# A causal pipeline that enters one cross step sooner, with its PSUM banks laid out anew

## The chip, the cores and the metric

One core of a Trainium2 chip runs the whole kernel. Its engines work side by side, each through its own list of instructions in order: PE (TensorE, matmuls and transposes), DVE (VectorE, reductions and elementwise work on PSUM and SBUF), ACT (ScalarE, exponentials and copies), POOL (GpSimd, elementwise work on SBUF) and SP (SyncE, which issues DMAs). They meet by semaphores. The metric is the device time of one execution in microseconds (us), the median over the runs.

## The reference, cut to what matters

The input x has 16 batches of 128 tokens by 256 channels. Two gated attention blocks follow each other, each on the layer norm of its input, each added to it:

```
x = x + tanh(g_xattn) * xattn(layernorm(x), ctx, mask)        # cross attention
x = x + tanh(g_ffn)   * ffn(layernorm(x), W_gate, W_qkv)      # causal attention

xattn: target and source are [128 channels, 256 positions]; q, k, v = W @ . + b
       16 heads of 8 channels, scores [256, 256] per head, masked softmax over the source, times v

ffn:   gating = softmax(x @ W_gate.T); idx = argmax(gating)          # one of 16 heads for each token
       q, k, v = split(x @ W_qkv.T), 16 heads of 16 channels
       k_shared, v_shared = k, gate * v of the token's chosen head   # one key and one value for all heads
       causal softmax(q k_shared / 4) v_shared over 128 tokens
```

All is float32 in the reference; the kernel forms the scores from bf16 pieces of q and k (three levels, six products of levels).

## The kernel before, in words

The kernel treats the 16 batches in two pipelines. In the cross step s (function `cross_step` of each engine; s runs from -4 to 17), PE makes the scores for the row maxima of batch s+1, head by head (`max_scores`, L614), DVE reduces each head's bank of 512 scores (L1094), PE makes the scores again with the maxima taken off (`exp_scores`, L640, eleven heads behind), ACT takes the exponential (L905), and PE multiplies with the values (`value_product`, L648). Outputs of batch s-2 are turned (`turn_outputs`, L665), normed on DVE, turned back and added to x (L1142, semaphore `x_updated`). The last cross maxima, those of batch 15, fall in step 14; the steps 15 to 17 only empty the pipeline.

In the causal step s (function `causal_step`; s runs from -3 to 16) four batches are under way. For batch s+3: layer norm on DVE, a turn of x on PE (`f_turn_x`, L742) and an ACT copy to `xnT`, projection to the gate and to q (`f_project_gq`, L756), then copies of q into three levels and a round trip through DRAM on SP, which lays the levels out as a stack. Also for batch s+3, at the step's end, the projection to k and v (`f_project_kv`, L749). For batch s+2: DVE chooses the head (`choose_head`, L1146), selects and sums k and v of that head (L1259, L1265), lays the key out in levels (`lay_out_k`, L1158), and PE turns the key rows (`f_turn_k`, L769), which ACT copies to `kf_stack`. For batch s+1: the score maxima in four banks of four heads each (`f_max_scores` on PE, L775; DVE reduction L1198; `split_max`, L1025; `f_turn_max`, L795). For batch s: scores with the maxima off (`f_exp_scores`, L800), exponentials (L960), the causal mask on POOL (L545), the product with the values (`f_value_product`, L808). For batch s-1: the outputs turned (`f_turn_outputs`, L815), normed (`finish`, L1172), added on POOL and stored.

The order of work is written out by hand: each engine runs its list. The first four causal steps stand inside cross steps: `JOIN = B + 1` puts the causal step s into the cross step s + 17, so -3 to 0 into the steps 14 to 17. Inside a cross step the place is a head: PE and ACT call the causal step after head 11, DVE after head 12, but the step -3 stands after head 15 on all three. SP and POOL call it at the end of the cross step's list. The causal steps 1 to 16 then run alone, one after the other. No engine leaves its causal step before it is through with it.

PSUM has eight banks. The cross maxima use banks 0, 5 (A) and 6 (B) in turn, the exponent scores 2 and 3, the values 4, projections and the turned maxima 7 (C), the outputs 1 (D). The causal steps use banks 0 and D for the score maxima, B for the turned x and the turned outputs, A for k and v, C for the gate and q. Because they use A and B, PE waits ahead of the step -3 until all 256 cross maxima are taken.

Of the kernel before, what the change touches and what calls it, by code (L numbers as in the profile page):

```python
# [97 lines left out]
def flamingo_kernel(nc, x, ctx_in, mask, g_xattn, g_ffn, Wq, bq, Wk, bk, Wv, bv, W_gate, W_qkv, out):  # L98
# [20 lines left out]
    with ExitStack() as stack:  # L119
# [10 lines left out]
        bank_max_f = [0, BANK_D]  # L130
# [63 lines left out]
        xnT = sb("xnT", [P, PT, T])  # L194
# [57 lines left out]

        def schedule(cross_step, causal_step):
# [5 lines left out]
        def entering(s):  # L259
            return [s + 4] if live(s + 4) else []  # L260

        JOIN = B + 1
        JOIN_HEAD = 11

        def joins(s, h, place):

            return s.c - JOIN >= -3 and h == (place if s.c - JOIN > -3 or place < JOIN_HEAD else H - 1)

# [30 lines left out]
        def _(sp):  # L301
# [86 lines left out]
            def cross_step(s):  # L388
                if s.c < -1:
                    load_inputs(s + 6)  # L390
                    write_levels(s + 4)
                    load_stack(s + 4)
                if s.c >= 0:
                    load_max(s)
                    write_levels(s + 3)
                if s.c >= -1:
                    load_inputs(s + 6)
                if s.c >= 0:
                    load_stack(s + 3)
# [3 lines left out]
                if joins(s, 0, 0):  # L403
                    causal_step(Batch(s.c - JOIN))

# [47 lines left out]
        def _(pool):  # L453
# [51 lines left out]
            def cross_step(s):  # L505
                if s.c == -4:
                    fill_values(0, 2)
                    for b in [Batch(0)] + moments_due(s):
                        inverse_std(rstd[:, b.slot(RING), :], S["norm_stats"], S["rstd_ready"], b)
                if s.c in (-2, -1):  # L510
                    fill_values(2 * (s.c + 3), 2 * (s.c + 4))
                if s.c == -1:
                    fill_causal()
                for new in entering(s):
                    levels = qk_levels[:, new.slot()]
                    pool.wait_ge(S["qk_copied"], new.times(2, 2))
# [18 lines left out]
                if joins(s, 0, 0):  # L535
                    causal_step(Batch(s.c - JOIN))
# [34 lines left out]
        def _(pe):  # L571
# [50 lines left out]
            def turn_max(b):  # L622
# [4 lines left out]
                if b.c == B - 1:  # L627
                    pe.wait_ge(S["f_q_copied"], 1)
# [72 lines left out]
            def cross_step(s):  # L701
# [3 lines left out]
                for h in range(H):  # L705
# [32 lines left out]
                    if joins(s, h, JOIN_HEAD):  # L738
                        causal_step(Batch(s.c - JOIN))


            def f_turn_x(b):  # L742

                pe.wait_ge(S["f_xn"], b.times(1, 1))
                for c in range(PT):
                    last = nc.tensor.transpose(psum[:, BANK_B, c * T:(c + 1) * T], xn_f[:, c * P:(c + 1) * P], ident[:, :])
                last.then_inc(S["f_xnT_mm"], 1)

            def f_project_kv(b):  # L749

                reached(pe, S["f_selected"], b, 1)
                for c in range(PT):
                    last = mm(psum[:, BANK_A, :], xnT[:, c, :], wfT[:, c, C:3 * C], start=(c == 0), stop=(c == PT - 1))  # L753
                last.then_inc(S["f_kv_mm"], 1)

            def f_project_gq(b):  # L756

                pe.wait_ge(S["f_xnT"], b.times(1, 1))
                if b.c < 2:
                    pe.wait_ge(S["maxT_copied"], B - 1 + b.c)  # L760
                for c in range(PT):
                    mm(psum[:, BANK_C, PT * T:PT * T + H], xnT[:, c, :], wgT[:, c, :], start=(c == 0), stop=(c == PT - 1))
                for t in range(PT):
                    for c in range(PT):
                        last = mm(psum[:, BANK_C, t * T:(t + 1) * T], wfT[:, c, t * P:(t + 1) * P], xnT[:, c, :],
# [3 lines left out]
            def f_turn_k(b):  # L769

                pe.wait_ge(S["f_kT_in"], b.times(1, 1))
                nc.tensor.transpose(psum[0:ROWS, bank_max_f[0], 0:T // 2].bitcast(BF16), kf_rows[:, :],
                                    ident_bf[:, :]).then_inc(S["f_kT_mm"], 1)

            def f_max_scores(b, n):  # L775
                if n == 0:
                    pe.wait_ge(S["f_kT"], b.times(1, 1))
                    pe.wait_ge(f_stack_in[b.slot()], b.uses(len(Q_RUNS) * DMA, len(Q_RUNS) * DMA))
                if n == 1:
                    reached(pe, S["f_maxT_copied"], b, 1)  # L780
                    if b.c < 2:
                        pe.wait_ge(S["x_updated"], B - 1 + b.c)
# [25 lines left out]
            def f_value_product(b):  # L808
                pe.wait_ge(S["f_masked"], b.times(4, 4))
# [5 lines left out]
            def f_turn_outputs(b):  # L815
                pe.wait_ge(S["f_pv_copied"], b.times(1, 1))
                for j in range(GROUPS):
                    last = nc.tensor.transpose(psum[:, BANK_B, j * P:(j + 1) * P], pvf_out[:, j * T:(j + 1) * T],
# [3 lines left out]
            def causal_step(s):  # L822
                before, nxt, nxt2, new = s + -1, s + 1, s + 2, s + 3
                if s.c == -3:
                    pe.wait_ge(S["causal_ready"], 1)
                    pe.wait_ge(S["max_taken"], H * B)
                for n in range(4):
                    if live(s):
                        f_exp_scores(s, n)
                    if live(nxt):  # L830
                        f_max_scores(nxt, n)
                    if n == 2 and live(new):
# [11 lines left out]
                if live(new):  # L844
                    f_project_kv(new)
# [7 lines left out]
        def _(act):  # L853
# [11 lines left out]
            def cross_step(s):  # L865
# [26 lines left out]
                for h in range(H):  # L892
# [49 lines left out]
                    if joins(s, h, JOIN_HEAD):  # L942
                        causal_step(Batch(s.c - JOIN))

            def causal_step(s):
# [7 lines left out]
                for n in range(4):  # L953
                    if n == 2 and live(new):
                        act.wait_ge(S["f_xnT_mm"], new.times(1, 1))
                        copy(xnT[:, :, :], psum[:, BANK_B, 0:PT * T].rearrange("p (c t) -> p c t", c=PT))\
# [30 lines left out]
                if live(nxt2):  # L987
                    act.wait_ge(S["f_kT_mm"], nxt2.times(1, 1))
                    copy(kf_stack[:, nxt2.slot(RING), :], psum[0:ROWS, bank_max_f[0], 0:T // 2].bitcast(BF16))\
# [6 lines left out]
        def _(dve):  # L996
# [73 lines left out]
            def cross_step(s):  # L1070
# [20 lines left out]
                for h in range(H):  # L1091
# [6 lines left out]
                    if joins(s, h, 12):  # L1098
# [73 lines left out]
            def finish(part, b, mark=None):  # L1172

                rows = psum[:, BANK_B, :].rearrange("p (j g x) -> p j g x", j=GROUPS, g=GROUPS)
# [16 lines left out]
            def causal_step(s):  # L1191
# [63 lines left out]
                if live(nxt2):  # L1255
# [3 lines left out]
                    v.tensor_tensor(kv_sel[:, :, :, :], psum[:, BANK_A, :].rearrange("p (k h d) -> p k h d", k=2, h=H),  # L1259
# [43 lines left out]
```

## Time and profile before

| What | Before |
|---|---|
| Median of 3 runs | 457.36 us (456.95 to 458.69) |
| Profiled execution: its own time | 457.47 us |
| Its span in the trace | 455.7 us |
| PE busy | 376.7 us (83%) |
| DVE busy | 362.8 us (80%) |
| ACT busy | 265.3 us (58%) |
| POOL busy | 171.2 us (38%) |

The span is what the trace covers; the rest of the execution's own time lies around it. A busy share is a mean over the whole span. It hides that the span has three parts with different limits: the cross steps with maxima up to about 261 us, the emptying of the cross pipeline with the first causal steps up to about 314 us, and the causal steps alone up to the end. So the rows are read by stretch, and within a stretch by the order on each engine. Granted clock 1.00 means that PE has its full clock, 0.50 half of it.

### The profile page before, as it was taken

The numbers are of one execution on the slowest core, as the hardware profiler recorded it, in microseconds if no ns is written. First come the engines' busy times: TensorE is split into PE (matmuls) and PEld (weight loads), VectorE is DVE, ScalarE is ACT, GpSimd is POOL, SyncE is SP. The second block draws the span as 40 slices with busy tenths as digits, with TensorE's granted clock in tenths as the row PEclk, the third lists the DMA queues.
The fourth block names the chain that finished last, engine by engine and source line by source line (L and its number), as shares of the span: only waits on it lengthen the run. The fifth ranks groups of instructions, "written<-read, shape, count | busy, mean of one in ns | idle before, by whom it ended". The sixth has DMA issues, their size and how long they took to land.

```text
span 455.7 us, 9312 instructions
## 1 busy us (share of the span) xinstructions
PE 376.7 (83%) x3206; PEld 174.8 (38%) x3206; DVE 362.8 (80%) x942; ACT 265.3 (58%) x620; POOL 171.2 (38%) x298
## 2 busy tenths in 40 slices
PE   4235689988899989988899889969998999899764
PEld 3112133433343343433433243335444554455231
DVE  4626788999889999989899914369999999999941
ACT  2230147788868877778788736635555555455432
POOL 2674441334413442233400011025555555555433
PEclk9999999999989999999999979999999999999965
DMA  3198865968645666555633001222223322323200
GB/s 107 45 178 178 165 166 145 212 138 181 160 105 134 158 155 161 139 121 122 148 103 54 4 19 37 53 55 52 68 66 95 96 69 68 80 79 100 68 24 23
DMA packets 62000, 47.06 MB, mean 103 GB/s; under 512 B 19992, under 2 KB 57322, under 8 KB 61954
## 3 DMA queue, kind: packets, MB, share of 16 engines
q1 hardware_dynamic: 61138, 46.08, 43.5%
q8 instruction: 26, 0.43, 0.4%
q10 hardware_dynamic: 816, 0.39, 0.3%
q14 instruction: 20, 0.16, 0.2%
HBM read 27.84 MB, written 17.92 MB: 100 GB/s over the span
## 4 chain that ended last, share of the span: by engine, by line
DVE 40%; PE 28%; ACT 11%; issue 9%; POOL 5%; DMA 5%; SPq 3%; POOLq 0%; DVEq 0%
DVE neg_max L1094 9%; DVE neg_max_f L1198 9%; PE psum L657 6%; ACT probs L905 6%; PE psum L616 5%; DMA xs<-in_x 3%; DVE kv_one L1265 3%; PE psum L642 2%; DVE kv_sel L1259 2%; POOL qk_rest L522 2%; PE psum L597 2%; POOL qk_f L518 2%; DVE kf_rows L1170 2%; PE psum L674 2%; DVE kf_rows L1169 2%
## 5 line engine op out<-in xcount | busy, mean ns | idle before, releaser
L1094 DVE TENSOR_REDUCE neg_max<-psum 128x2 f32<-128x512 f32 x256 | 166.5, 683 | 13.7 <-PE psum L616 10.9
L905 ACT ACTIVATE probs<-psum 128x512 f32<-128x512 f32 x256 | 144.5, 597 | 36.1 <-PE psum L642 34.3
L616 PE MATMUL psum<-stacks 54*128 54x256 bf16 x512 | 96.1, 290 | 24.4 <-ACT probs L905 10.3
L642 PE MATMUL psum<-stacks 57*128 57x256 bf16 x512 | 92.6, 279 | 0.7
L657 PE MATMUL psum<-probs,v_cols 128*32 128x256 f32 x1024 | 83.1, 397 | 1.5 <-ACT pv_out L855 0.4
L616 PEld LDWEIGHTS psum<-stacks 54*128 54x128 bf16 x512 | 33.4, 96 | 90.5 <-DVE neg_max L1094 53.6
L518 POOL TENSOR_TENSOR qk_f<-qk_raw,mask_all 128x512 f32<-128x512 f32 x16 | 20.5, 1282 | 88.7 <-ACT qk_raw L855 88.2
L1198 DVE TENSOR_REDUCE neg_max_f<-psum 128x4 f32<-128x512 f32 x64 | 43.6, 688 | 11.5 <-PE psum L789 11.5
L545 POOL TENSOR_SCALAR_AFFINE_SELECT probs_f<-probs_f 128x512 f32<-128x512 f32 x64 | 40.8, 649 | 23.2 <-ACT probs_f L960 20.4
L960 ACT ACTIVATE probs_f<-psum 128x512 f32<-128x512 f32 x64 | 36.2, 595 | 6.3 <-PE psum L804 6.0
L642 PEld LDWEIGHTS psum<-stacks 57*128 57x128 bf16 x512 | 31.2, 95 | 9.2 <-ACT probs L905 5.3
L465 POOL TENSOR_TENSOR rstd_f<-rstd_f,half_power 128x1 f32<-128x1 f32 x16 | 8.8, 551 | 66.7 <-DVE rstd_f L1044 66.7
L753 PE MATMUL psum<-wfT,xnT 128*128 128x512 f32 x64 | 32.6, 632 | 0.4 <-DVE kv_sel L1259 0.4
L657 PEld LDWEIGHTS psum<-probs,v_cols 128*32 128x32 f32 x1024 | 20.8, 108 | 29.5 <-issue 28.9
L855 ACT ACTIVATE qk_raw<-psum,bias_col 128x256 f32<-128x256 f32 x32 | 14.6, 473 | 30.0 <-PE psum L598 30.0
L522 POOL TENSOR_TENSOR qk_rest<-qk_f,qk_levels 128x512 f32<-128x512 f32 x16 | 18.5, 1159 | 31.2 <-ACT qk_levels L855 31.2
L804 PE MATMUL psum<-qf_stack,kf_stack 99*128 99x512 bf16 x64 | 26.0, 411 | 2.4 <-DMA qf_stack<-maxf_rows 1.6
L785 PE MATMUL psum<-causal_bf,ident_bf 128*128 128x512 bf16 x64 | 25.7, 402 | 2.5 <-ACT kf_stack L855 1.4
L597 PE MATMUL psum<-xn,wT 128*128 128x256 f32 x32 | 13.8, 518 | 15.3 <-DVE xn L1047 14.5
L789 PE MATMUL psum<-kf_stack,qf_stack 96*128 96x128 bf16 x256 | 25.8, 224 | 0.0
L789 PEld LDWEIGHTS psum<-kf_stack,qf_stack 96*128 96x128 bf16 x256 | 20.6, 101 | 10.8 <-issue 1.9
L1039 DVE BATCH_NORM_STATS2 stats<-xs 128x6 f32<-128x256 f32 x16 | 6.7, 417 | 22.6 <-DMA xs<-in_x 22.6
(130 smaller groups left out, 603.3 us busy)
## 6 DMA issues: line engine op xcount, KB each, us to landing
stacks<-pairs SPq DMA_DIRECT2D x32, 384.0 KB
pairs<-qk_levels SPq DMA_DIRECT2D x31, 192.0 KB, 2.2
pairs<-qk_levels SPq DMA_DIRECT2D x31, 128.0 KB, 2.1
qf_levels<-qf_lev SPq DMA_DIRECT2D x32, 96.0 KB, 1.8
qf_stack<-qf_levels SPq DMA_DIRECT2D x16, 192.0 KB, 2.9
xs<-in_x SPq DMA_DIRECT2D x16, 128.0 KB, 4.0
ctx<-in_ctx SPq DMA_DIRECT2D x16, 128.0 KB, 2.1
mask_all<-in_mask_Bx1x_fk SPq DMA_DIRECT2D x16, 128.0 KB, 3.6
```

Source lines behind the costliest of these rows:

```text
L518: nc.gpsimd.tensor_tensor(qk_f[:, :, :], qk_raw[:, :, :], mask_all[:, new.slot(RING), :].unsqueeze(1).to_broadcast([P, 2, C]), ALU.mult).t ...
L522: nc.gpsimd.tensor_tensor(qk_rest[:, :, :], qk_f[:, :, :], levels[:, :, 0, :], ALU.subtract)\
L545: nc.gpsimd.affine_select(out=part, in_=part, compare_op=ALU.is_ge, fill=0.0, base=0, pattern=[[0, GROUPS], [1, T]], channel_multiplier=-1)\
L616: last = mm(psum[:, bank_max[b.times(H, h) % len(bank_max)], t * C:(t + 1) * C], stacks[first:first + MAX_X, b.slot(RING), 0, h // 2, t * ...
L642: last = mm(psum[:, bank_exp[h % 2], t * C:(t + 1) * C], stacks[first:first + ROWS_X, b.slot(RING), 1, h // 2, t * P:(t + 1) * P], stacks[ ...
L657: last = mm(psum[j * 32:(j + 1) * 32, BANK_PV, region * C:(region + 1) * C], v_cols[:, b.slot(V_RING), t, GROUPS * quad + j, :], probs[:, ...
L753: last = mm(psum[:, BANK_A, :], xnT[:, c, :], wfT[:, c, C:3 * C], start=(c == 0), stop=(c == PT - 1))
L789: last = mm(psum[:, bank, j * T:(j + 1) * T], qf_stack[0:MAX_ROW, b.slot(RING), GROUPS * n + j, :], kf_stack[0:MAX_ROW, b.slot(RING), :], ...
L905: nc.scalar.activation(probs[:, quad % 2, j, :], psum[:, bank_exp[e % 2], :], ACT.Exp)\
L960: nc.scalar.activation(probs_f[:, s.slot(), n * BANK:(n + 1) * BANK], psum[:, bank_exp[n % 2], :], ACT.Exp).then_inc(S["f_exp_done"], 1)
L1094: v.tensor_reduce(out=neg_max[:, nxt.slot(), h % 2, h // 2 * PT:(h // 2 + 1) * PT], in_=psum[:, bank_max[nxt.times(H, h) % len(bank_max)], ...
L1198: v.tensor_reduce(out=neg_max_f[:, n * GROUPS:(n + 1) * GROUPS], in_=psum[:, bank_max_f[n % 2], :] .rearrange("p (h t) -> p h t", h=GROUPS ...
```

## The change

`JOIN` becomes 16: the causal steps -3 to 1 stand in the cross steps 13 to 17, and 2 to 16 run alone. So -3 stands at the end of step 13 and -2 inside step 14, the step of the last cross maxima. The places in the cross step are written out for each step, for PE and ACT first and DVE second. The banks are laid out so that the causal steps -3 and -2 stay off 0, A and B: x is turned in C; k and v of batch 0 are projected and its key turned in D, those of the other batches in A; the score maxima use 0 and B; the causal outputs D. `f_project_kv` moves from the end of the step (batch s+3) to the middle of the next one (batch s+2), between the second and third pair of score matmuls. `xnT` gets two buffers for that. Waits are set to match.

```diff
-        bank_max_f = [0, BANK_D]
+        bank_max_f = [0, BANK_B]
-        xnT = sb("xnT", [P, PT, T])
+        xnT = sb("xnT", [P, 2, PT, T])
-            for s in range(1, B + 1):
+            for s in range(B + 2 - JOIN, B + 1):
                 causal_step(Batch(s))
-        JOIN = B + 1
-        JOIN_HEAD = 11
+        JOIN = B
+        PLACES = {-3: (H - 1, H - 1), -2: (11, 11), -1: (7, 5), 0: (H - 1, 9), 1: (7, 9)}
+        def joins(s, h, vector):
+            return s.c - JOIN in PLACES and h == PLACES[s.c - JOIN][vector]
+        def bank_kv(b):
+            return BANK_D if b.c == 0 else BANK_A
...
             def turn_max(b):
-                if b.c == B - 1:
-                    pe.wait_ge(S["f_q_copied"], 1)
+                if b.c - JOIN >= -2:
+                    pe.wait_ge(S["f_q_copied"], b.c - JOIN + 3)
             def turn_outputs(b):
-                if b.c == B - 1:
-                    pe.wait_ge(S["f_maxT_copied"], 1)
+                if b.c - JOIN == -3:
+                    pe.wait_ge(S["f_kT"], 1)
             def f_turn_x(b):
                 pe.wait_ge(S["f_xn"], b.times(1, 1))
+                reached(pe, S["f_q_copied"], b, 1)
+                if b.c < 3:
+                    pe.wait_ge(S["maxT_copied"], JOIN - 2 + b.c)
-                    last = nc.tensor.transpose(psum[:, BANK_B, c * T:(c + 1) * T], ...
+                    last = nc.tensor.transpose(psum[:, BANK_C, c * T:(c + 1) * T], ...
             def f_project_kv(b):
-                reached(pe, S["f_selected"], b, 1)
+                if b.c == 0:
+                    pe.wait_ge(S["x_updated"], JOIN - 3)
+                elif b.c == 1:
+                    pe.wait_ge(S["max_taken"], H * B)
+                else:
+                    pe.wait_ge(S["f_kT"], b.c)
-                    last = mm(psum[:, BANK_A, :], xnT[:, c, :], ...
+                    last = mm(psum[:, bank_kv(b), :], xnT[:, b.slot(), c, :], ...
             def f_turn_k(b):
-                nc.tensor.transpose(psum[0:ROWS, bank_max_f[0], ...
+                nc.tensor.transpose(psum[0:ROWS, bank_kv(b), ...
             def f_value_product(b):
+                if b.c == 0:
+                    pe.wait_ge(S["pv_copied"], B)
             def f_turn_outputs(b):
+                if b.c == 0:
+                    pe.wait_ge(S["x_updated"], B)
+                else:
+                    pe.wait_ge(S["f_y_ready"], b.c)
             def causal_step(s):
                 if s.c == -3:
                     pe.wait_ge(S["causal_ready"], 1)
-                    pe.wait_ge(S["max_taken"], H * B)
                 for n in range(4):
                     if live(s):
                         f_exp_scores(s, n)
                     if live(nxt):
                         f_max_scores(nxt, n)
+                    if n == 1 and live(nxt2):
+                        f_project_kv(nxt2)
                     if n == 2 and live(new):
                         f_turn_x(new)
                 if live(new):
                     f_project_gq(new)
                 if live(before):
-                    if not live(new):
-                        reached(pe, S["f_y_ready"], before, 1)
                     f_turn_outputs(before)
                 if live(nxt):
                     f_turn_max(nxt)
                 if live(s):
                     f_value_product(s)
-                if live(new):
-                    f_project_kv(new)
                 if live(nxt2):
                     f_turn_k(nxt2)
```

The waits on `maxT_copied` in `f_project_gq` and on `x_updated` in `f_max_scores` go; the first score maxima of batch 0 wait for all 256 cross maxima. ACT's and DVE's instructions read the new banks and buffers and are otherwise the same, in the same order within a causal step.

## Rows read from the trace of the kernel before

**Rows 1.** Stretches: length, busy us (instructions) by engine, granted clock, DMA share, GB/s
```profile
core 0: us, PE busy (x) PEld busy (x) DVE busy (x) ACT busy (x) POOL busy (x), PEclk, DMA share, GB/s
262.30:269.10 6.80, 5.43 (x17) 4.02 (x18) 1.07 (x5) 1.39 (x5) 0.97 (x2) 0.50 0.01 2
301.00:305.00 4.00, 1.99 (x22) 1.06 (x23) 1.04 (x4) 0.87 (x2) 0.00 (x0) 1.00 0.46 123
432.90:439.70 6.80, 5.87 (x28) 3.42 (x29) 3.16 (x7) 2.67 (x5) 3.06 (x5) 0.50 0.06 19
125.70:129.10 3.40, 3.40 (x28) 1.36 (x20) 2.11 (x6) 1.66 (x4) 0.00 (x0) 0.50 0.51 74
315.47:426.87 111.40, 101.60 (x673) 54.55 (x672) 103.93 (x333) 59.32 (x169) 61.11 (x96) 1.00 0.31 80
```

**Rows 2.** Timeline of DVE: start us, us, engine, line, operation, tiles, count [idle before]
```profile
324.76 0.69 DVE L1198 TENSOR_REDUCE neg_max_f<-psum 128x4 f32<-128x512 f32 x1 [0.45 <-PE psum L789]
...
326.36 0.23 DVE L1156 TENSOR_SCALAR chosen<-rank,rank_top 128x16 f32<-128x16 f32 x1
326.50 1.35 DVE L1198 TENSOR_REDUCE neg_max_f<-psum 128x4 f32<-128x512 f32 x2
...
332.06 0.64 DVE L1170 TENSOR_TENSOR kf_rows<-kf_rest,kf_rows 128x16 bf16<-128x16 f32 x1
...
334.04 0.69 DVE L1198 TENSOR_REDUCE neg_max_f<-psum 128x4 f32<-128x512 f32 x1 [0.45 <-PE psum L789]
...
426.87 0.69 DVE L1198 TENSOR_REDUCE neg_max_f<-psum 128x4 f32<-128x512 f32 x1 [0.78 <-PE psum L789]
```

**Rows 3.** Timeline of PE in the same period
```profile
324.33 0.39 PE L789 MATMUL psum<-kf_stack,qf_stack 96*128 96x128 bf16 x4
...
325.00 0.39 PE L789 MATMUL psum<-kf_stack,qf_stack 96*128 96x128 bf16 x4
325.22 0.38 PE L804 MATMUL psum<-qf_stack,kf_stack 99*128 99x512 bf16 x1
...
325.73 0.39 PE L789 MATMUL psum<-kf_stack,qf_stack 96*128 96x128 bf16 x4
...
329.21 1.06 PE L811 MATMUL psum<-probs_f,vf_cols 128*32 128x512 f32 x8
330.21 1.99 PE L753 MATMUL psum<-wfT,xnT 128*128 128x512 f32 x4
332.76 0.26 PE L772 MATMUL psum<-ident_bf,kf_rows 128*99 128x128 bf16 x1 [0.57 <-DVE kf_rows L1170]
```

**Rows 4.** Timeline of PE where the causal steps enter, and in the tail
```profile
260.05 0.27 PE L642 MATMUL psum<-stacks 57*128 57x256 bf16 x1
263.19 0.66 PE L746 MATMUL psum<-ident,xn_f 128*128 128x128 f32 x2 [2.88 <-DVE xn_f L1047]
...
267.04 2.90 PE L753 MATMUL psum<-wfT,xnT 128*128 128x512 f32 x4
269.88 0.39 PE L642 MATMUL psum<-stacks 57*128 57x256 bf16 x2
...
278.19 0.44 PE L746 MATMUL psum<-ident,xn_f 128*128 128x128 f32 x2
...
280.95 1.88 PE L753 MATMUL psum<-wfT,xnT 128*128 128x512 f32 x4
282.67 0.22 PE L772 MATMUL psum<-ident_bf,kf_rows 128*99 128x128 bf16 x1
...
293.38 0.39 PE L785 MATMUL psum<-causal_bf,ident_bf 128*128 128x512 bf16 x1
...
301.16 1.07 PE L657 MATMUL psum<-probs,v_cols 128*32 128x256 f32 x16
...
305.15 0.38 PE L804 MATMUL psum<-qf_stack,kf_stack 99*128 99x512 bf16 x1
...
433.83 0.34 PE L772 MATMUL psum<-ident_bf,kf_rows 128*99 128x128 bf16 x1 [2.07 <-DVE kf_rows L1170]
```

**Rows 5.** The kv projection's matmuls: count, shortest, median and longest ns, first and last
```profile
L753 PE MATMUL psum<-wfT,xnT x64: 592/592/1061, 267.0 to 424.4; 128*128 128x512 f32 x64
```

More of the change, by code:

```diff
@@ L534, in cross_step @@
                         place_values(new)
-                if joins(s, 0, 0):
+                if s.c - JOIN in PLACES:
                     causal_step(Batch(s.c - JOIN))
@@ L744, in f_turn_x @@
                 pe.wait_ge(S["f_xn"], b.times(1, 1))
+                reached(pe, S["f_q_copied"], b, 1)
+                if b.c < 3:
+                    pe.wait_ge(S["maxT_copied"], JOIN - 2 + b.c)
                 for c in range(PT):
-                    last = nc.tensor.transpose(psum[:, BANK_B, c * T:(c + 1) * T], xn_f[:, c * P:(c + 1) * P], ident[:, :])
+                    last = nc.tensor.transpose(psum[:, BANK_C, c * T:(c + 1) * T], xn_f[:, c * P:(c + 1) * P], ident[:, :])
                 last.then_inc(S["f_xnT_mm"], 1)
             def f_project_kv(b):
-                reached(pe, S["f_selected"], b, 1)
+                if b.c == 0:
[4 more added lines that the diff above has]
+                    pe.wait_ge(S["f_kT"], b.c)
                 for c in range(PT):
-                    last = mm(psum[:, BANK_A, :], xnT[:, c, :], wfT[:, c, C:3 * C], start=(c == 0), stop=(c == PT - 1))
+                    last = mm(psum[:, bank_kv(b), :], xnT[:, b.slot(), c, :], wfT[:, c, C:3 * C], start=(c == 0), stop=(c == PT - 1))
                 last.then_inc(S["f_kv_mm"], 1)
@@ L758, in f_project_gq @@
                 pe.wait_ge(S["f_xnT"], b.times(1, 1))
-                if b.c < 2:
-                    pe.wait_ge(S["maxT_copied"], B - 1 + b.c)
                 for c in range(PT):
-                    mm(psum[:, BANK_C, PT * T:PT * T + H], xnT[:, c, :], wgT[:, c, :], start=(c == 0), stop=(c == PT - 1))
+                    mm(psum[:, BANK_C, PT * T:PT * T + H], xnT[:, b.slot(), c, :], wgT[:, c, :], start=(c == 0), stop=(c == PT - 1))
                 for t in range(PT):
                     for c in range(PT):
-                        last = mm(psum[:, BANK_C, t * T:(t + 1) * T], wfT[:, c, t * P:(t + 1) * P], xnT[:, c, :],
+                        last = mm(psum[:, BANK_C, t * T:(t + 1) * T], wfT[:, c, t * P:(t + 1) * P], xnT[:, b.slot(), c, :],
                                   start=(c == 0), stop=(c == PT - 1))
@@ L771, in f_turn_k @@
                 pe.wait_ge(S["f_kT_in"], b.times(1, 1))
-                nc.tensor.transpose(psum[0:ROWS, bank_max_f[0], 0:T // 2].bitcast(BF16), kf_rows[:, :],
+                nc.tensor.transpose(psum[0:ROWS, bank_kv(b), 0:T // 2].bitcast(BF16), kf_rows[:, :],
                                     ident_bf[:, :]).then_inc(S["f_kT_mm"], 1)
@@ L815, in f_turn_outputs @@
             def f_turn_outputs(b):
+                if b.c == 0:
+                    pe.wait_ge(S["x_updated"], B)
+                else:
+                    pe.wait_ge(S["f_y_ready"], b.c)
                 pe.wait_ge(S["f_pv_copied"], b.times(1, 1))
                 for j in range(GROUPS):
-                    last = nc.tensor.transpose(psum[:, BANK_B, j * P:(j + 1) * P], pvf_out[:, j * T:(j + 1) * T],
+                    last = nc.tensor.transpose(psum[:, BANK_D, j * P:(j + 1) * P], pvf_out[:, j * T:(j + 1) * T],
                                                ident[:, :])
@@ L955, in causal_step @@
                         act.wait_ge(S["f_xnT_mm"], new.times(1, 1))
-                        copy(xnT[:, :, :], psum[:, BANK_B, 0:PT * T].rearrange("p (c t) -> p c t", c=PT))\
+                        copy(xnT[:, new.slot(), :, :], psum[:, BANK_C, 0:PT * T].rearrange("p (c t) -> p c t", c=PT))\
                             .then_inc(S["f_xnT"], 1)
@@ L988, in causal_step @@
                     act.wait_ge(S["f_kT_mm"], nxt2.times(1, 1))
-                    copy(kf_stack[:, nxt2.slot(RING), :], psum[0:ROWS, bank_max_f[0], 0:T // 2].bitcast(BF16))\
+                    copy(kf_stack[:, nxt2.slot(RING), :], psum[0:ROWS, bank_kv(nxt2), 0:T // 2].bitcast(BF16))\
                         .then_inc(S["f_kT"], 1)
@@ L1172, in finish @@
             def finish(part, b, mark=None):
-                rows = psum[:, BANK_B, :].rearrange("p (j g x) -> p j g x", j=GROUPS, g=GROUPS)
+                rows = psum[:, BANK_D, :].rearrange("p (j g x) -> p j g x", j=GROUPS, g=GROUPS)
                 if part == 0:
@@ L1258, in causal_step @@
                     dve.wait_ge(S["f_kv_mm"], nxt2.times(1, 1))
-                    v.tensor_tensor(kv_sel[:, :, :, :], psum[:, BANK_A, :].rearrange("p (k h d) -> p k h d", k=2, h=H),
+                    v.tensor_tensor(kv_sel[:, :, :, :], psum[:, bank_kv(nxt2), :].rearrange("p (k h d) -> p k h d", k=2, h=H),
                                     chosen[:, :].unsqueeze(1).unsqueeze(3).to_broadcast([P, 2, H, DF]), ALU.mult)\
```

17 lines of the change are left out of this document (7 added, 10 removed).

## The prediction, made before the change was run

> **What bounds the kernel now.** I read the busy shares in stretches first, then the timelines of VectorE (DVE) and TensorE (PE) over one period of the causal part that runs alone, then PE's timeline where the causal pipeline enters the cross steps.
>
> In the stretch from 315.47 to 426.87 [rows 1] DVE is busy for 103.9 of 111.4 us and PE for 101.6, at a granted clock of 1.00, which is 2.4 GHz: both look full, so the order of their work decides. The period comes from the first score maximum of the step at 324.76 and that at 426.87, eleven steps later [rows 2]: 102.11 / 11 = 9.28 us. Inside one period DVE never stops from the first maximum (324.76) to the last piece of the key rows (332.06 + 0.64 = 332.70); then PE turns the keys (332.76), ScalarE (ACT) copies them, PE makes the next score bank and DVE reduces it at 334.04 [rows 2, 3]. That loop is the bound, and DVE's in-order list is nearly all of it. PE has its one real rest in front of the turning of the keys, 0.57 us [rows 3]: the kv projection, four matmuls at 330.21, stands in front of it and is over before the key rows are.
>
> At the entry the causal steps are not beside the cross work but between its pieces, because PE takes its list in order: the step -3 holds PE from about 260.3 (260.05 + 0.27) to 269.88, the step -2 from 278.19 to about 282.8, the step -1 from 293.38 to 301.16, the step 0 from 305.15 on [rows 4].
>
> **The change part by part.**
>
> *kv projected a step later.* The four matmuls leave the end of the step and stand behind the second score bank, ahead of the second pair of exponent scores and the third score bank. How much PE that is: at full clock from 280.95 to the next matmul at 282.67, 1.72 us [rows 4]. Where it stood before, DVE's chain covered it; taking it away there shortens nothing, and PE then rests 2.5 us ahead of the turning of the keys: the value products end at 329.21 + 1.06 = 330.27, and nothing follows until 332.76 [rows 3]. Where it goes, count for the period shown. The exponent scores that were issued at 325.22 are issued at 325.22 + 1.72 = 326.94. The bank's two groups of matmuls follow at 0.22 us each (325.00 to 325.22 is one such group), so the third bank's last group is at 327.38, and DVE starts 0.43 behind that (324.33 to 324.76), at 327.81; it started at 326.50, straight behind the choice of the head [rows 2, 3]. Then PE still has the turning of x, the fourth exponent scores and the fourth bank, four groups of 0.22 to 0.23: last group at 328.28, reduction from 328.71 to 329.40. Before, the pair of reductions ended at 326.50 + 1.35 = 327.85. DVE, which waited for nothing there, is late by 1.55 us in each period, and nothing behind it on DVE can be drawn forward. Bounds: 0 if PE could make the banks earlier, and 1.99 if the whole projection as listed counts [rows 3]. I take 1.55, since every term of it is a start on one of the two timelines. It applies to the 13 steps 1 to 13 that still project kv: 13 x 1.55 = 20.2 us (0 to 25.9). In the steps -1 and 0 it is in the entry's account.
>
> *The rest of PE that this opens.* No row shows PE with 2.5 us of rest in every period. The nearest: a rest of 2.88 us ahead of 263.19 goes with a stretch at 0.50 (1.2 GHz) of 6.8 us; in the tail a rest of 2.07 us ahead of the last turning of the keys goes with another of 6.8 us at 0.50 from 432.9; a stretch of 3.4 us at 0.50 from 125.7 came after smaller rests; but from 301 to 305, with PE busy for only 1.99 of 4.0 us, the clock stays at 1.00 [rows 1, 4]. From the turning of the keys to the fourth score bank PE is now the bound (its groups follow without a gap in the count above), so a stretch of 3.4 us there at half the clock does 1.7 us less work: the projection's matmul is 592 ns at one level and up to 1061 at the other [rows 5]. Price of a fall: 1.7 us, between 0 (it falls beside DVE's own work) and 3.4 (a long stretch). I take a fall in 8 of the 13 periods, 13.6 us (0 to 44).
>
> The Trainium skill ("TensorE: Matmul & The Clock Gate", section "A second HAM failure mode: psum-queue depth-cycling") describes a kernel whose PE rests briefly between groups of matmuls in every iteration and whose clock swings between the two levels for it. By that rule each of the 13 periods would lose its 1.7 us, 22 us in all; by the row from 301 to 305 none would, and the sum without clock is the first rival.
>
> *Entry one cross step sooner.* One causal step (9.28 us) no longer runs alone, and five instead of four stand in cross steps; as PE runs them in order, they are paid there. Step by step against before [rows 4]:
> Step -3: the projection goes out (267.04 to 269.88, 2.84 us at half clock), but ACT's copies for q still stand ahead of its next exponentials, and the dense maxima have to start again; I take -2.0 (-2.8 to 0).
> Step -2: 4.6 us before, in a cross step that had no maxima left. Now DVE's list holds both, the maxima stop for the whole step, ACT's exponentials behind it too; I take +2.4 (0 to +4.8).
> Step -1: 7.8 before; the projection ahead of the third bank lengthens it by up to 1.55, and takes 1.99 off the end where DVE is the later one; I take +0.9 (0 to +1.6).
> Steps 0 and 1 together with the last cross step between them: 1.55 for step 0 (step 1's is in the sum above), and less waiting for the last cross outputs, which can now be copied under step 0; I take +1.4 (-2 to +3).
> Sum +2.7 us (-5 to +9). The lower end is what would be left if the sooner entry hid most of a step.
>
> *The new banks and waits.* Turning x in bank 7 waits for the q copy of the batch before, which ACT does one step earlier; the projection waits for the key copy on which the first score bank already waited; the causal outputs wait for the y of the batch before, formed a period earlier. Behind each stands the rest of PE's list, but each was met long before; nothing. Doubled xnT, SP's queue and POOL's list: the same DMAs and instructions a step sooner, in the same order behind the cross step's own; SP and POOL rest in most of each period. Nothing, and if a cross stack's maximum rows came late behind the causal writes, about one transfer of a microsecond or two, which the entry's upper end holds.
>
> **Sum.** The profiled execution took 457.47 us (span 455.70 and 1.77 around it), 0.11 above the median of the runs shown. 457.5 + 20.2 + 13.6 + 2.7 = 494.0 us.
>
> **The rivals.**
> *The clock holds.* The rests do not bring the clock down, as from 301 to 305 [rows 1]. 457.5 + 20.2 + 2.7 = 480.4 us. Against it: PE rests of two microseconds and more were followed by half clock in both places where they occur [rows 1, 4].
> *Covered.* The projection fits under DVE's own work (its cost 0) and only the entry counts: 457.5 + 2.7 = 460.2 us, with a good entry no change. For it: DVE is the fuller engine. Against it: the count on PE, in which the third bank has only 0.3 us to spare (325.73 + 0.43 against 326.50) [rows 2, 3].
> *Faster.* The place is the cross steps with maxima: the step -3 and -2 lie under the maxima, so that one period of 9.28 us goes, and the projection lets the keys be turned earlier. Price -9.3 + 2.7 = -6.6: 450.9 us. It decides from the point at which the third maximum starts within 0.5 us of the choice of the head and the maxima of the last cross batch go on while PE does the step -3. Against it: DVE and PE take their lists in order, and PE holds whole causal steps [rows 4].
> *Worse.* Each period falls to half clock for a long stretch, 13 x 3 = 39 us: 457.5 + 20.2 + 39 + 2.7 = 519 us.
>
> **How the numbers follow.** Forecast 0.58 (484 to 506), the clock holds 0.20 (474 to 484), covered 0.08, faster 0.07, worse 0.07. The range 470 to 508 takes the first two, leaving out 0.22 less what of the others reaches in: its low end is the held clock with an entry 5 us better and the projection a little cheaper (480.4 - 10), its high end the forecast with a fall in all 13 periods (8.5 more) and 5 us of the entry's upper bound. What a measurement can tell from no change is about 0.5%, 2.3 us. Faster by more: 0.07. Within: 0.04, half of the covered case. Slower: 0.89.
>
> **What would show it.** In the profile after: the period of the causal part, by the first score maxima, near 10.8 us without and 12 to 13 with a fall of the clock; DVE waiting for PE ahead of the third maximum, by 1.3 us, which it never did; PE resting about 2.5 us ahead of each turning of the keys; stretches at half clock inside the causal part; the first maximum of step 1 some 3 us later than at 315.47. It is wrong if the period stays at 9.3 us, or if DVE's wait ahead of the third maximum is there and the period does not grow by it.

## The result and the profile after

The changed kernel took 514.09 us (508.47 to 514.75, six runs) against 458.02 us for the kernel before on the same chip: 1.118 times the time, with a 95% interval of 1.113 to 1.123. The direction and the two mechanisms were forecast; the price of the second one, the fall of the clock, was not. 494 us were predicted, and the result lies above the range that ended at 508.

The profiled execution took 508.47 us, the shortest of the six. Its span is 506.8 us, 51.1 us more than the 455.7 before; the account below holds for it, and what the other executions took on top of it, 5.6 us at the median, no trace of them shows. The page shows the loss as a lower clock and as lower shares of both full engines:

```profile
span 506.8 us, 9338 instructions
PE 400.9 (79%) x3206; PEld 187.8 (37%) x3206; DVE 367.8 (73%) x942; ACT 266.7 (53%) x620; POOL 170.5 (34%) x298
PEclk9999569999999999999989889798977777777786
```

The row of the granted clock before:

```profile
PEclk9999999999989999999999979999999999999965
```

PE has the same 3206 matmuls but is busy for 24 us longer (376.7 before). The granted clock, all nines before over the causal steps that run alone, up to the tail, has sevens in its last quarter. The 5 and the 6 near the start of the row after are no part of the loss. They lie in cross steps that are the same in both kernels, and the score matmuls there (50 to 73 us) are slow in both, with medians of 414 ns after and 393 ns before against a shortest of 269, though the row before has nines there. The first cross maximum of batch 14 starts at 238.02 us after and at 238.49 before.

The first score maxima of the steps divide the 51.1 us. In DVE's timeline after, those of step 1, 2 and 13 start at 319.42, 332.00 and 475.29; before, those of step 2 and 13 start at 324.76 and 426.87 [rows 2], and that of step 1 at 315.47:

```profile
319.42 0.69 DVE L1211 TENSOR_REDUCE neg_max_f<-psum 128x4 f32<-128x512 f32 x1
...
332.00 0.69 DVE L1211 TENSOR_REDUCE neg_max_f<-psum 128x4 f32<-128x512 f32 x1 [0.45 <-PE psum L799]
333.00 0.69 DVE L1211 TENSOR_REDUCE neg_max_f<-psum 128x4 f32<-128x512 f32 x1
333.60 0.23 DVE L1169 TENSOR_SCALAR chosen<-rank,rank_top 128x16 f32<-128x16 f32 x1
335.10 0.69 DVE L1211 TENSOR_REDUCE neg_max_f<-psum 128x4 f32<-128x512 f32 x1 [1.26 <-PE psum L799]
335.98 0.69 DVE L1211 TENSOR_REDUCE neg_max_f<-psum 128x4 f32<-128x512 f32 x1 [0.20 <-PE psum L799]
...
342.97 0.69 DVE L1211 TENSOR_REDUCE neg_max_f<-psum 128x4 f32<-128x512 f32 x1 [0.45 <-PE psum L799]
...
407.03 0.69 DVE L1211 TENSOR_REDUCE neg_max_f<-psum 128x4 f32<-128x512 f32 x1 [0.95 <-PE psum L799]
408.31 0.69 DVE L1211 TENSOR_REDUCE neg_max_f<-psum 128x4 f32<-128x512 f32 x1 [0.19 <-PE psum L799]
412.30 0.69 DVE L1211 TENSOR_REDUCE neg_max_f<-psum 128x4 f32<-128x512 f32 x1 [3.16 <-PE psum L799]
413.19 0.69 DVE L1211 TENSOR_REDUCE neg_max_f<-psum 128x4 f32<-128x512 f32 x1 [0.20 <-PE psum L799]
420.68 0.69 DVE L1211 TENSOR_REDUCE neg_max_f<-psum 128x4 f32<-128x512 f32 x1 [0.95 <-PE psum L799]
...
475.29 0.69 DVE L1211 TENSOR_REDUCE neg_max_f<-psum 128x4 f32<-128x512 f32 x1 [1.28 <-PE psum L799]
```

Up to step 2 the kernel is 332.00 - 324.76 = 7.2 us later, 3.95 of them (319.42 - 315.47) by step 1, where the entry ends. The eleven periods from step 2 to step 13 take 143.29 us instead of 102.11, 41.2 us more. From step 13 to the end it is 31.5 instead of 28.8, 2.7 us more. Together 51.1 us.

Two kinds of period stand in these rows. The one from 332.00 runs at full clock and takes 10.97 us, 1.69 more than the 9.28 before; DVE, which waited nowhere between the first and the last reduction before, now waits 1.26 us ahead of the third and 0.20 ahead of the fourth. The one from 407.03 takes 13.65 us, and there DVE waits 3.16 us ahead of the third. PE's timeline of the two shows why:

```profile
330.72 0.26 PE L782 MATMUL psum<-ident_bf,kf_rows 128*99 128x128 bf16 x1 [2.48 <-DVE kf_rows L1183]
...
332.24 0.39 PE L799 MATMUL psum<-kf_stack,qf_stack 96*128 96x128 bf16 x4
332.46 1.94 PE L765 MATMUL psum<-wfT,xnT 128*128 128x512 f32 x4
334.23 0.38 PE L814 MATMUL psum<-qf_stack,kf_stack 99*128 99x512 bf16 x1
334.67 0.39 PE L799 MATMUL psum<-kf_stack,qf_stack 96*128 96x128 bf16 x4
...
405.25 0.34 PE L782 MATMUL psum<-ident_bf,kf_rows 128*99 128x128 bf16 x1 [2.48 <-DVE kf_rows L1183]
...
407.64 0.63 PE L799 MATMUL psum<-kf_stack,qf_stack 96*128 96x128 bf16 x4
408.07 3.53 PE L765 MATMUL psum<-wfT,xnT 128*128 128x512 f32 x4
411.88 0.39 PE L799 MATMUL psum<-kf_stack,qf_stack 96*128 96x128 bf16 x4
```

The projection now stands between the second and the third bank, and PE's next matmul comes 1.77 us behind its start at full clock. Ahead of both periods PE has rested 2.48 us before the turning of the keys, as counted. In the second the projection's matmuls take 3.53 us, and the stretch has half the clock (columns as in [rows 1]):

```profile
331.00:343.00 12.00, 9.04 (x64) 5.19 (x64) 9.50 (x35) 6.02 (x18) 5.67 (x9) 1.00 0.31 81
404.50:411.30 6.80, 6.05 (x17) 2.73 (x18) 3.46 (x13) 1.65 (x5) 2.48 (x4) 0.50 0.44 108
411.30:418.10 6.80, 4.94 (x40) 3.09 (x38) 5.50 (x16) 3.36 (x9) 2.53 (x5) 1.00 0.01 3
```

What had to be tested: that the projection's place alone does this, that the rest ahead of the turning of the keys brings the clock down and by itself costs time, and what the entry, the banks and the new waits are worth.

### The profile page after: what moved, and what is told of

The parts are those of the page before. It is cut to its first block, busy times and chain, and to the rows that moved or that the text cites. A ratio compares the mean times of both kernels' runs of the same rounds, so it can differ in the third digit from the quotient of the medians.

```text
span 506.8 us, 9338 instructions
## 1 busy us (share of the span) xinstructions
PE 400.9 (79%) x3206; PEld 187.8 (37%) x3206; DVE 367.8 (73%) x942; ACT 266.7 (53%) x620; POOL 170.5 (34%) x298
## 4 chain that ended last, share of the span: by engine, by line
PE 45%; DVE 25%; ACT 10%; issue 8%; POOL 4%; DMA 4%; SPq 3%; POOLq 0%; DVEq 0%
PE psum L765 8%; PE psum L661 7%; PE psum L620 6%; ACT probs L918 6%; DVE neg_max L1107 4%; PE psum L795 4%; PE psum L799 4%; PE psum L814 3%; DVE kv_one L1278 3%; DMA xs<-in_x 3%; DVE neg_max_f L1211 3%; PE psum L646 2%; DVE kv_sel L1272 2%; PE psum L678 2%; DVE kf_rows L1183 2%
## 5 line engine op out<-in xcount | busy, mean ns | idle before, releaser
L661 PE MATMUL psum<-probs,v_cols 128*32 128x256 f32 x1024 | 84.8, 404 | 1.8 <-ACT pv_out L868 0.6
L765 PE MATMUL psum<-wfT,xnT 128*128 128x512 f32 x64 | 47.7, 890 | 0.0
L868 ACT ACTIVATE xnT<-psum 128x256 f32<-128x256 f32 x16 | 6.1, 384 | 57.5 <-PE psum L753 57.5
L782 PE MATMUL psum<-ident_bf,kf_rows 128*99 128x128 bf16 x16 | 4.9, 308 | 36.7 <-DVE kf_rows L1183 36.7
L814 PE MATMUL psum<-qf_stack,kf_stack 99*128 99x512 bf16 x64 | 29.6, 465 | 2.2 <-DMA qf_stack<-maxf_rows 1.6
L799 PEld LDWEIGHTS psum<-kf_stack,qf_stack 96*128 96x128 bf16 x256 | 23.8, 113 | 19.0 <-issue 9.7
L795 PE MATMUL psum<-causal_bf,ident_bf 128*128 128x512 bf16 x64 | 29.6, 463 | 0.7 <-ACT kf_stack L868 0.2
L799 PE MATMUL psum<-kf_stack,qf_stack 96*128 96x128 bf16 x256 | 30.1, 250 | 0.0
```

Of the source, the lines that this page charges most:

```text
L661: last = mm(psum[j * 32:(j + 1) * 32, BANK_PV, region * C:(region + 1) * C], v_cols[:, b.slot(V_RING), t, GROUPS * quad + j, :], probs[:, ...
L765: last = mm(psum[:, bank_kv(b), :], xnT[:, b.slot(), c, :], wfT[:, c, C:3 * C], start=(c == 0), stop=(c == PT - 1))
L795: mm(psum[:, bank, :].rearrange("p (h t) -> p h t", h=GROUPS), ident_bf[:, :], causal_bf[:, :].unsqueeze(1).to_broadcast([P, GROUPS, T]), ...
L799: last = mm(psum[:, bank, j * T:(j + 1) * T], qf_stack[0:MAX_ROW, b.slot(RING), GROUPS * n + j, :], kf_stack[0:MAX_ROW, b.slot(RING), :], ...
L814: mm(psum[:, bank_exp[n % 2], :], kf_stack[:, b.slot(RING), :], qf_stack[:, b.slot(RING), GROUPS * n:GROUPS * (n + 1), :], start=True, sto ...
```

## The experiments

**One part of the change alone.** The kernel before, with only the projection moved:

```diff
-        xnT = sb("xnT", [P, PT, T])
+        xnT = sb("xnT", [P, 2, PT, T])
...
                     if live(nxt):
                         f_max_scores(nxt, n)
+                    if n == 1 and live(nxt2):
+                        f_project_kv(nxt2)
...
-                if live(new):
-                    f_project_kv(new)
```

> The kernel before with one part of the change alone: k and v projected in the middle of the next step (and the two buffers of xnT for it); banks, places and the step of entry as before. Theory (the projection ahead of the third score bank holds DVE back by 1.7 us in each period, and the rest of PE that it opens brings the clock down): the period is 10.97 us where the clock holds and 12.6 to 13.7 where it fell, 500 to 510 us in all. Rival (the new banks and their waits, or the sooner entry, make the loss): the period stays at 9.3 us and the time at 456 to 460 us.

It took 515.92 us, 1.126 times the kernel before (1.122 to 1.131): the whole loss, and not less than the changed kernel's. Its periods settle at the same length:

```profile
414.81 0.69 DVE L1198 TENSOR_REDUCE neg_max_f<-psum 128x4 f32<-128x512 f32 x1 [0.96 <-PE psum L789]
416.09 0.69 DVE L1198 TENSOR_REDUCE neg_max_f<-psum 128x4 f32<-128x512 f32 x1 [0.19 <-PE psum L789]
420.08 0.69 DVE L1198 TENSOR_REDUCE neg_max_f<-psum 128x4 f32<-128x512 f32 x1 [3.16 <-PE psum L789]
...
428.46 0.69 DVE L1198 TENSOR_REDUCE neg_max_f<-psum 128x4 f32<-128x512 f32 x1 [0.96 <-PE psum L789]
```

428.46 - 414.81 = 13.65 us, with the same 3.16 us ahead of the third maximum. Neither the banks nor the new waits nor the sooner entry are needed for it. The time lies above the 500 to 510 that were expected; the clock had been priced too low here as well. The periods are 13.65 us long from step 3 on (346.56), in the changed kernel's profiled execution only from step 6 on.

**PE's rest filled.** The changed kernel, with two needless matmuls where PE rests; nothing reads what they write (the wait keeps them off bank C until q has been copied out of it):

```diff
                 if live(s):
                     f_value_product(s)
+                if live(new) and s.c >= 1:
+                    pe.wait_ge(S["f_q_copied"], new.times(1, 1))
+                    for i in range(2):
+                        mm(psum[:, BANK_C, :], xnT[:, new.slot(), i % PT, :], wfT[:, i % PT, C:3 * C], start=True, stop=True)
                 if live(nxt2):
                     f_turn_k(nxt2)
```

> The changed kernel with two needless matmuls of the projection's size (1.7 us of PE at full clock) behind the value products, where PE rests ahead of the turning of the keys, in the steps 1 to 12; their result is not used. Theory (the rest brings the clock down, and the low clock is worth some 26 us): the clock stays at 1.00 in those steps, every period is 10.97 us, 487 to 492 us in all. Rival (the low clock is only a sign of PE's resting and costs nothing, the long periods come from another wait): 512 us or more, as more work is added.

With more work the kernel became 29.8 us faster: 484.25 us (483.17 to 484.55). The ten periods from step 2 to step 12 run at full clock:

```profile
332.35:442.08 109.73, 100.74 (x601) 54.13 (x600) 89.21 (x281) 50.05 (x141) 51.34 (x81) 1.00 0.26 68
```

109.73 / 10 = 10.97 us, each of them now the full-clock period. PE's rest ahead of the turning of the keys is 0.57 us here, as it was before the change. So the low clock is worth about 30 us of the loss, and the delay of the third bank remains: 1.69 us in 13 periods, 22 us of the 26 that still stand against the kernel before.

**Half of that.** The same with `range(1)`.

> As the run before, with one such matmul (0.86 us): the rest of PE is 1.6 us long. Theory: fewer falls of the clock, a time between 488 and 508 us. Rival: 513 us or more.

493.75 us in both of its two runs. PE's rest is 1.42 us here, not the 1.6 that were expected:

```profile
345.40 0.26 PE L782 MATMUL psum<-ident_bf,kf_rows 128*99 128x128 bf16 x1 [1.42 <-DVE kf_rows L1187]
```

In its trace periods of 12.66 and 10.97 us take turns at first (334.02, 346.68, 357.65, 370.32 for the first maxima). In the eleven periods from step 2 to step 13 the clock falls four times, for 3.4 us each (334.5, 358.4, 402.7 and 416.4), and in the last three periods not at all. So a rest of 1.42 us still brings the clock down, but less often and for a shorter time than 2.48 us. Half of the filling gave back 20.3 of the 29.8 us.

**The rest without the delay.** The kernel before with the projection left out for the batches 4 to 15; one small matmul stands in its place:

```diff
                 reached(pe, S["f_selected"], b, 1)
-                for c in range(PT):
-                    last = mm(psum[:, BANK_A, :], xnT[:, c, :], wfT[:, c, C:3 * C], ...
+                if b.c >= 4:
+                    last = mm(psum[:, BANK_A, 0:H], xnT[:, 0, :], wgT[:, 0, :], start=True, stop=True)
+                else:
+                    for c in range(PT):
+                        last = mm(psum[:, BANK_A, :], xnT[:, c, :], wfT[:, c, C:3 * C], ...
```

> The kernel before with the projection of k and v left out for the batches 4 to 15 (one small matmul stands for it): 1.7 us less PE work in each of 12 periods, and the same rest of PE as in the changed kernel ahead of the turning of the keys, with nothing put ahead of the third score bank. Theory (the rest alone brings the clock down): stretches at half clock in most periods, and the time goes up to 465 to 480 us although work is left out. Rival (the clock falls for another reason, or its fall costs nothing off the projection): 450 to 458 us.

470.18 us, 1.027 times the kernel before (1.020 to 1.033): less work, and 12 us slower. PE's timeline, and the stretch over the twelve periods from step 1 to step 13:

```profile
330.38 0.39 PE L753 MATMUL psum<-wgT,xnT 128*128 128x16 f32 x2
332.93 0.35 PE L775 MATMUL psum<-ident_bf,kf_rows 128*99 128x128 bf16 x1 [2.15 <-DVE kf_rows L1173]
```

```profile
314.30:438.43 124.13, 101.84 (x649) 63.65 (x648) 103.61 (x333) 60.16 (x169) 60.33 (x96) 0.82 0.27 70
```

PE rests 2.15 us where it rested 0.57 [rows 3], the mean clock falls from 1.00 [rows 1] to 0.82, and a period takes 10.34 us on average instead of 9.28. The rest alone brings the clock down and costs 1.06 us a period, without anything standing ahead of the third bank. The mean hides a pattern of three periods:

```profile
332.80:343.00 10.20, 10.07 (x48) 6.95 (x52) 6.10 (x22) 4.15 (x12) 3.45 (x7) 0.50 0.26 71
343.00:363.50 20.50, 15.10 (x118) 8.78 (x110) 19.74 (x64) 10.90 (x31) 11.69 (x19) 1.00 0.28 73
```

After a first fall of 3.4 us the clock is down for 10.2 us in every third period, not in most periods, as the expectation had it; three periods take 396.23 - 365.48 = 30.75 us (first maxima of the steps 6 and 9) instead of 27.85, so such a fall costs 2.9 us. Of the eight rests of 2.15 us in these periods five were followed by a fall and three were not. In the changed kernel a stretch of 6.8 us costs 13.65 - 10.97 = 2.7 us and comes in each of the later periods. Why it comes less often here was not tested.

**The projection elsewhere in the same step.** Behind the fourth bank, all else as changed:

```diff
-                    if n == 1 and live(nxt2):
-                        f_project_kv(nxt2)
                     if n == 2 and live(new):
                         f_turn_x(new)
+                if live(nxt2):
+                    f_project_kv(nxt2)
                 if live(new):
                     f_project_gq(new)
```

> The changed kernel with the projection of k and v moved behind the fourth score bank, in the same step; all else as changed. Theory: DVE's reductions are no longer held back, PE has no long rest, the period is 9.3 us at full clock, and only the entry is left of the change: 455 to 462 us. Rival (the new banks and waits cost in each period): 490 us or more.

475.70 us: 38 us are back, but not the 52 to 59 that were expected. A period at full clock is 339.06 - 329.32 = 9.74 us, and DVE's only new wait in it is this:

```profile
335.27 0.26 DVE L1190 RECIPROCAL recip_f<-psum 128x16 f32<-128x16 f32 x1 [1.01 <-PE psum L834]
```

The turned outputs now stand behind the projection on PE, and DVE, in order, waits for them with the key's sum behind the reciprocal. PE still rests 1.16 us ahead of the turning of the keys and 0.4 us more behind it, where the exponent scores wait for the maximum rows' DMA, and the clock still falls: five times in the eleven periods from step 2 to step 13, for 3.4 us each.

**The projection behind the turned outputs.** All else is as changed, but the maximum rows are turned ahead of the projection to the gate and q:

```diff
-                if live(new):
-                    f_project_gq(new)
                 if live(before):
                     f_turn_outputs(before)
+                if live(nxt2) and live(nxt):
+                    f_project_kv(nxt2)
                 if live(nxt):
                     f_turn_max(nxt)
+                if live(new):
+                    f_project_gq(new)
```

(ACT's copy of the maximum rows goes ahead of its copies of q; batch 0, in whose step there are no maxima, keeps the place of the change.)

> The changed kernel, sooner entry and new banks kept, with PE's list re-ordered: where a batch has score maxima in the step, the projection of k and v stands behind the turned outputs, and the gate and q projection behind the turned maxima (ACT copies the maximum rows ahead of q to match). Theory (only the place of the projection costs; the run before it lost 0.45 us a period because the outputs and the maximum rows stood behind it): the period is 9.3 to 9.4 us at full clock, PE's rests are under 1 us, 452 to 459 us. Rival (banks, waits or entry cost too): 465 us or more.

465.02 us, 1.015 times the kernel before (1.010 to 1.020). The clock holds, the period is (422.92 - 322.87) / 10 = 10.0 us. The expectation of 9.3 to 9.4 fell by two waits of DVE:

```profile
353.98 0.71 DVE L1062 TENSOR_SCALAR xn_f<-xs,meanvar_f,rstd_f 128x256 f32<-128x256 f32 x1 [0.34 <-POOL rstd_f L469]
358.23 0.69 DVE L1274 TENSOR_TENSOR kv_sel<-psum,chosen 128x512 f32<-128x512 f32 x1 [0.39 <-PE psum L765]
```

The selection of k and v waits 0.39 us for the projection itself. And POOL, whose list holds the levels of q ahead of the next layer norm, comes 0.34 us late because q is projected later. Together 0.73 us, the difference of 10.0 to 9.28. With the projection in the middle of the later step there was a new wait wherever it stood in these three kernels.

**The entry by itself.** The kernel of the last experiment, with the entry of the kernel before:

```diff
-        JOIN = B
-        PLACES = {-3: (H - 1, H - 1), -2: (11, 11), -1: (7, 5), 0: (H - 1, 9), 1: (7, 9)}
+        JOIN = B + 1
+        PLACES = {-3: (H - 1, H - 1), -2: (11, 12), -1: (11, 12), 0: (11, 12)}
...
-                if b.c < 3:
+                if b.c < 2:
                     pe.wait_ge(S["maxT_copied"], JOIN - 2 + b.c)
```

> As the run before, with the entry of the kernel before (the causal step -3 in the cross step 14, heads 11 and 12). Theory (the sooner entry is worth about 3 us by itself, which is how far the first maxima of step 1 differ between the changed kernel and the one with the projection's move alone): 2 to 4 us more than the run before it. Rival (the sooner entry is a loss of 2.7 us, as was predicted): 2 to 4 us less.

466.40 us (463.44 to 469.06) against 465.02 (463.90 to 466.64): 1.4 us more, within the spread of the runs. The first maximum of step 1 starts at 315.05 instead of 313.30, so the sooner entry brought that point forward by 1.75 us, but what arrives at the end cannot be told from nothing by these runs.

**Only the projection put back.** The sooner entry and the new banks kept; for the batches 2 to 15 the projection stands at the end of the step again, and the key is turned in bank 0. The projection then waits for `f_selected`, as before the change:

```diff
+        def bank_turn(b):
+            return BANK_D if b.c == 0 else bank_max_f[0]
...
-                    if n == 1 and live(nxt2):
+                    if n == 1 and nxt2.c in (0, 1):
                         f_project_kv(nxt2)
...
+                if live(new) and new.c >= 2:
+                    f_project_kv(new)
                 if live(nxt2):
                     f_turn_k(nxt2)
```

> The changed kernel with its sooner entry and new banks, and the projection of k and v back at the end of the step for the batches 2 to 15 (the key is then turned in bank 0); batches 0 and 1 are projected in the middle of the next step. Theory (the projection's place made the loss; the sooner entry is a small gain, 1.7 us by the first maxima of step 1 in the two runs before): the period is 9.28 us, the clock holds, 453 to 457 us, at or just under the kernel before. Rival (the sooner entry gains nothing): 458 to 462 us.

457.84 us against 457.44, a ratio of 1.000 (0.997 to 1.003). The twelve periods from step 1 to step 13:

```profile
316.21:427.90 111.69, 101.33 (x669) 54.37 (x668) 104.25 (x334) 59.68 (x170) 61.62 (x96) 1.00 0.30 78
```

The clock is 1.00 again. This is before's row from 315.47 to 426.87 [rows 1] almost number for number. All of the 56 us that were lost are back. The small gain that was expected of the entry did not show: step 1 starts 0.7 us later than before, and the end comes 27.2 us behind step 13 instead of 28.8. The two even out; without the projection in the middle of the step, the sooner entry is worth nothing that can be measured, either way. No version beat the kernel before.

## Why the prediction was wrong in its size

*The projection's place: 1.55 us a period predicted, 1.69 measured.* The count from starts on two timelines held: DVE waits 1.26 us for the third bank and 0.20 for the fourth, 1.46 of the 1.69. The place alone makes the loss (the first experiment).

*PE's rest ahead of the turning of the keys: 2.5 us predicted, 2.48 measured.*

*The price of the clock: 13.6 us predicted, about 26 measured.* This is the step that failed: a term of the sum that was sized wrongly in both of its factors, the number of falls and the price of one. In the eleven periods from step 2 to step 13, 41.2 us were lost; the delay takes 11 x 1.69 = 18.6 of them, the clock the other 22.6, about 2.1 us a period. All 13 periods, from step 1 to step 14, take 168.39 us (319.42 to 487.81) instead of 120.15, and less 13 x 1.69 for the delay that leaves 26.3 us for the clock. The forecast had a fall in 8 of 13 periods at 1.7 us each, 1.0 a period. A fall of 3.4 us did cost that: the period from 342.97 to 355.62 took 12.65 us, 1.68 more than 10.97. But the periods from step 6 on all fell, and each for long: 6.8 us at 0.50, 2.7 us lost. The stretch of 3.4 us from which 1.7 was priced came after small rests; the two rests of more than 2 us that the trace before shows behind its first 50 us each went with a stretch of 6.8 us [rows 1, 4]. Those were the nearer rows, and they were named, but the price was taken from the third. At 2.7 us in each of the 13 periods the sum is 457.5 + 20.2 + 35.1 + 2.7 = 515.5 us. That is the case of the rival called worse (3 us in each period, 519 us), which had a chance of 0.07 and came nearer to the measured 514 than the forecast did.

The Trainium skill ("TensorE: Matmul & The Clock Gate", section "A second HAM failure mode: psum-queue depth-cycling") describes a kernel whose PE rests briefly between its groups of matmuls in each iteration and whose clock swings between the two levels for it. Read as a fall in every period, as the forecast reads it, it gives 13 falls; the trace agrees for 11 of the 13 periods, as only those that began at 332.00 and 355.62 took 10.97 us.

The row from 301 to 305, where the clock held with PE half at rest [rows 1], did not carry over. PE's rests in it were shorter than the 2.48 us of the changed kernel:

```profile
303.04 0.63 PE L674 MATMUL psum<-ident,pv_out 128*128 128x128 f32 x4 [0.81 <-ACT pv_out L855]
304.87 0.44 PE L682 MATMUL psum<-ident,attn_t 128*128 128x128 f32 x2 [1.20 <-DVE attn_t L1065]
```

*The entry: +2.7 us predicted, 3.95 measured.* The forecast's account of the entry ends at the first maximum of step 1, which came 3.95 us later, within its bounds of -5 to +9. It holds the delay of the third bank in the steps -1 and 0, as in the forecast, and falls of the clock, of which the forecast's account of the entry had none. With the projection back at the end of the step from batch 2 on, the same point is 0.7 us later and the end no later (the last experiment). So the sooner entry gains nothing, as forecast; how the 3.95 us divide over its steps was not followed up.

*The new banks and waits: nothing predicted, and nothing found*, since the last experiment keeps them and runs as the kernel before, but for the bank in which the key is turned and the projection's wait, which go back with the projection. The reason given for POOL was wrong: it does not rest in most of a period, as it is busy for 61.11 of 111.40 us [rows 1], and with the projection behind the outputs DVE did wait for it.

*The rivals.* Covered and faster fell with DVE's first wait ahead of the third maximum. The clock holds fell with the row at 0.50; where the clock does hold, in the second experiment, 484.25 us were measured, near its figure of 480.4.

## What to carry to other kernels

Where two engines are both nearly full, look at which one has the chain and what its in-order list waits for; a piece of work on the other engine that is free at the end of the period may cost its whole length in the middle of it. Ask too what a moved piece leaves behind: the rest of PE where it stood cost more here (some 26 us) than the delay where it went (22 us). A price for a fall of the clock is to be read from stretches that followed a like rest, with their whole length, and taken in every period if the rest comes in every period.

## What the runs showed of the hardware that was not expected

Work left out made the kernel slower, and needless work made it faster. With 1.7 us of PE work taken out of each of twelve periods the time went up by 12 us; with about as much useless work added to the changed kernel it went down by 30 us. Both go with the granted clock of the stretches shown: 0.82 instead of 1.00, and 1.00 instead of about half the time at 0.50.

The periods settle. In the changed kernel those of 10.97 and about 12.6 us take turns at first; from 379.75 on (step 6), the seven periods up to 475.29 are 13.65 us long on average, 95.54 / 7, each with its stretch at half clock, and the projection moved alone came to the same 13.65. From there on the clock fell once in each period: 6.8 us at 0.50 and 6.8 us at 1.00 take turns (404.50 to 411.30 and 411.30 to 418.10), and together they are as long as the period. Nothing in the traces made the loop leave that state before the work changed in the tail. Why just this length was not tested.

By and large the clock was down for more of the time the longer PE rested ahead of the turning of the keys. The counts are for the eleven periods from step 2 to step 13. With rests of 0.57 us (the kernel before, and the rest filled) and 0.78 us (the projection behind the outputs) it did not fall. With 1.16 us, and 0.4 us more behind it (the projection behind the banks), it fell five times and with 1.42 us (half filled) four times, each for 3.4 us. With 2.15 us (the projection left out) it fell four times for 10.2 us each, and with 2.48 us (the change) ten times, eight of them for 6.8 us. But single rests of 2.15 and of 2.48 us passed without a fall, so these runs give no length at which it must fall.
